# Routed experts in units of two widths: 16 of 512 rows and 7 of 256

## What was changed

An expert's last part, when it has 256 pairs or fewer, goes to a unit of 256 slots. `xg` and `yg` shrink from 23 x 512 to 16 x 512 + 7 x 256 slots, and the routing's arithmetic counts full and odd units for each expert. Units 3, 6, ..., 21 are narrow. A narrow unit has 4 steps: each puts two 128-column pieces of the hidden layer, 256 rows each, side by side in one bank, with two Silus (the biases differ) and twelve products for the output, all to one bank. Both column halves of its rows are turned into one bank. The next unit's weights are split at steps 0, 1, 2 of a narrow unit and step 0 of the one after; a load of W1 waits for the split of the W1 before and no longer for that of W2.

```
+NF = 16
+NROW = NF * 512 + (NU - NF) * 256
+HALF = tuple(range(3, NU, 3))
...
-        steps = [(u, it) for u in range(NUN) for it in range(8)]
+        slots = lambda u: 4 if u in HALF else 8
+        halves = lambda u: 1 if u in HALF else 2
+        steps = [(u, it) for u in range(NUN) for it in range(slots(u))]
+        AT = [sum(map(slots, range(u))) for u in range(NUN + 1)]
+        TURN = [sum(map(halves, range(u))) for u in range(NUN + 1)]
+        late = lambda u, it: it // 2 if u in HALF else it
+        halvings = {}
+        for u in range(NU):
+            for i in range(4):
+                at_ = ((u, 0), (u, 1), (u, 2), (u + 1, 0))[i] if u in HALF else (u, 2 + i)
+                halvings.setdefault(at_, []).append((u + 1, i // 2, i % 2))
...
                     if u >= 2:
+                        e.wait_ge(s_split, 4 * (u - 1) - 2)
+                    e.dma_start(rview[0], w1a[v].rearrange("a (k p) e -> p (a k) e", p=P)).then_inc(s_w1, 16)
+                    if u >= 2:
                         e.wait_ge(s_split, 4 * (u - 1))
-                    e.dma_start(rview[0], w1a[v].rearrange("a (k p) e -> p (a k) e", p=P)).then_inc(s_w1, 16)
                     e.dma_start(rview[1], w2a[v].rearrange("a (k p) e -> p (a k) e", p=P)).then_inc(s_w2, 16)
...
-                e.activation(HF[q % 2][:], wbank("h", q)[:], ACT.Silu, bias=BU[i][:, it:it + 1]).then_inc(s_hf, 1)
+                for a in range(2 if u in HALF else 0):
+                    sl = slice(256 * a, 256 * a + 256)
+                    t = e.activation(HF[q % 2][:, sl], wbank("h", q)[:, sl], ACT.Silu, bias=BU[i][:, 2 * it + a:2 * it + a + 1])
+                if u not in HALF:
+                    t = e.activation(HF[q % 2][:], wbank("h", q)[:], ACT.Silu, bias=BU[i][:, it:it + 1])
+                t.then_inc(s_hf, 1)
...
-                if u in weights and it == 2:
+                if u in weights and it == late(u, 2):
...
-                if u in weights and it == 4:
+                if u in weights and it == late(u, 4):
...
-                if u1 <= NU and it in (2, 3, 4, 5):
-                    m, half = (it - 2) // 2, it % 2
+                for kind, k, c in turned_halves(q):
+                    if kind == "t":
+                        low_rows(k, c)
+                for u1, m, half in halvings.get((u, it), ()):
                     h_, l_ = WB[u1 % 2][2 * m], WB[u1 % 2][2 * m + 1]
                     if half == 0:
                         e.wait_ge((s_w1, s_w2)[m], 16 * u1)
                         if u1 >= 2:
-                            e.wait_ge(s_ob, 8 * (u1 - 1))
+                            e.wait_ge(s_ob, AT[u1 - 1])
                         e.tensor_copy(h_[:], rview[m]).then_inc(s_split, 1)
                     else:
-                        e.wait_ge(s_split, 4 * u + 2 * m + 1)
+                        e.wait_ge(s_split, 4 * u1 - 3 + 2 * m)
                         e.tensor_tensor(l_[:], rview[m], h_[:].bitcast(F32), ALU.subtract).then_inc(s_split, 1)
...
-                    c_ = slice(it * P, (it + 1) * P)
-                    n = 0
-                    for wt_, xt_ in ((W1h, xh_), (W1h, xl_), (W1l, xh_)):
-                        for k in range(2):
-                            t = e.matmul(bk[:], wt_[:, k, c_], xt_[k], start=(n == 0), stop=(n == 5))
-                            n += 1
+                    for a in range(3 - halves(u)):
+                        c_ = slice((it * 2 + a) * P, (it * 2 + a + 1) * P) if u in HALF else slice(it * P, (it + 1) * P)
+                        n = 0
+                        for wt_, xt_ in ((W1h, xh_), (W1h, xl_), (W1l, xh_)):
+                            for k in range(2):
+                                t = e.matmul(bk[:, a * wide:(a + 1) * wide], wt_[:, k, c_], xt_[k], start=(n == 0), stop=(n == 5))
+                                n += 1
...
                     for b2 in range(2):
+                        to, row = (ob[0], 2 * it + b2) if u in HALF else (ob[b2], it)
                         for j in range(2):
                             c_ = slice((2 * b2 + j) * P, (2 * b2 + j + 1) * P)
                             for m, (ht, wt_) in enumerate(((hh, W2h), (hl, W2h), (hh, W2l))):
-                                t = e.matmul(ob[b2][:, j * D:(j + 1) * D], ht[:, c_], wt_[:, it, :],
-                                             start=(it == 0 and j == 0 and m == 0), stop=(it == 7 and m == 2), skip_group_check=True)
+                                t = e.matmul(to[:, j * D:(j + 1) * D], ht[:, c_], wt_[:, row, :],
+                                             start=(row == 0 and j == 0 and m == 0), stop=(row == 7 and m == 2), skip_group_check=True)
```

More of the change, by code:

```diff
@@ L19 @@
 NU = 23
+NF = 16
+NROW = NF * 512 + (NU - NF) * 256
+NZ = (NROW + 511) // 512
+HALF = tuple(range(3, NU, 3))
+INDEX = tuple(u - len([w for w in HALF if w < u]) if u not in HALF else NF + HALF.index(u) for u in range(NU))
 class Count:
@@ L77, in program @@
         md = nc.dram_tensor("md", [NSEQ, P, 2, 4, 16], F32, kind="Internal").ap()
-        xg = nc.dram_tensor("xg", [NU * 512, D], F32, kind="Internal").ap()
-        yg = nc.dram_tensor("yg", [NU * 512, D], F32, kind="Internal").ap()
+        xg = nc.dram_tensor("xg", [NROW, D], F32, kind="Internal").ap()
+        yg = nc.dram_tensor("yg", [NROW, D], F32, kind="Internal").ap()
         sd = nc.dram_tensor("sd", [P, NT, D], F32, kind="Internal").ap()
@@ L134, in program @@
         cin = sbt("cin", [P, NT, 8])
-        uc = sbt("uc", [P, 8])
-        ui = sbt("ui", [P, 8])
+        nfull, nhalf, odd, sfull, sodd, edge, shift = (sbt(k, [P, 8]) for k in ("nfull", "nhalf", "odd", "sfull", "sodd", "edge", "shift"))
+        ceil_ = sbt("ceil", [P, 16])
+        ceili = sbt("ceili", [P, 16], U32)
+        joi = sbt("joi", [P, 24], I32)
+        jo = sbt("jo", [P, 24])
+        ek = sbt("ek", [P, 24])
         sf = sbt("sf", [P, NT])
@@ L167, in program @@
                                      "idf", "pd", "m1", "m2", "ms", "cnts", *[f"scan{x}" for x in range(8)],
-                                     *[f"uc{x}" for x in range(8)], "ui", "jf", "ej0", *[f"ej{x}" for x in range(1, 8)], "eid", "ub",
-                                     "pos0", "pos1", "pos2", "pos", "p1a", "p1", "p2", "f1m", "f1", "sl1", "f2m", "f2", "sl2"])
+                                     "lim", "over", "full", "half", "odd", "sfull", "sodd", "jf", "jh", "jo", "jcf", "ej0", "jco", "ek", "ej1", "ej", "eid",
+                                     "edge", "xf", "start", "xo", "xs", "sh0", "sh1",
+                                     "pos0", "pos1", "pos2", "past", "past2", "pos3", "pos", "p1a", "p1", "p2", "f1m", "f1", "sl1", "f2m", "f2", "sl2"])
         r_act = Count(sem("r_act"), ["exp", "p2"])
@@ L286, in zeros @@
                 for u in units:
[L287 to L288 removed]
+                    to = xg[u * 512:min(u * 512 + 512, NROW), :].rearrange("(a p) d -> p a d", p=P)
+                    e.dma_start(to, zt[:].rearrange("p (a m) -> p a m", a=1).to_broadcast(list(to.shape))).then_inc(s_xgz, 16)
             e.wait_ge(*a_dve.at("zt"))
@@ L329, in sp_a @@
             sums(1)
-            zeros(*range(16, NU))
+            zeros(*range(16, NZ))
             for n in range(NSEQ):
@@ L363, in sp_a @@
             e.wait_ge(s_row, 16 * 8)
-            e.wait_ge(s_xgz, 16 * NU)
+            e.wait_ge(s_xgz, 16 * NZ)
             e.wait_ge(s_bu[0], 16)
@@ L398, in pool_a @@
             e.iota(eji[:], pattern=[[1, 24]], base=0, channel_multiplier=0).then_inc(s_const, 1)
+            e.iota(joi[:], pattern=[[-1, 24]], base=NU - 1, channel_multiplier=0).then_inc(s_const, 1)
+            e.iota(ceili[:], pattern=[[256, 16]], base=0, channel_multiplier=0).then_inc(s_const, 1)
             e.wait_ge(*a_act.at("ced"))
@@ L605, in route @@
                 elif q == 8:
+                    over = idf[:].rearrange("p n f -> p (n f)")[:, 0:128].rearrange("p (x k) -> p x k", k=16)
+                    e.wait_ge(s_const, 20)
+                    e.tensor_copy(ceil_[:], ceili[:]).then_inc(R, 1)
+                    e.wait_ge(*r_dve.at("lim"))
                     e.wait_ge(*r_dve.at("scan7"))
[L607 to L610, removed]
@@ L611, in route @@
-                    e.wait_ge(*r_dve.at("uc7"))
-                    e.tensor_tensor_scan(ui[:], ones[:, 0:8], uc[:], 0.0, ALU.mult, ALU.add).then_inc(R, 1)
+                    e.tensor_tensor(over, cin[:, NT - 1, :].rearrange("p (x k) -> p x k", k=1).to_broadcast([P, 8, 16]),
+                                    ceil_[:].rearrange("p (x k) -> p x k", x=1).to_broadcast([P, 8, 16]), ALU.is_gt).then_inc(R, 1)
+                    e.wait_ge(*r_dve.at("over"))
+                    pair = over.rearrange("p x (k two) -> p x two k", two=2)
@@ new lines, in route @@
+                    e.tensor_reduce(nfull[:], pair[:, :, 1, :], AX.X, ALU.add).then_inc(R, 1)
+                    e.tensor_reduce(nhalf[:], pair[:, :, 0, :], AX.X, ALU.add).then_inc(R, 1)
```

(127 more changed lines are left out.)

7 lines of the change are left out of this document (2 added, 5 removed).

## What the kernel has to compute

```
gate = softmax(gelu(xn @ Wr1 + br1) @ Wr2 + br2)      # 4096 rows, 8 experts, the top 2 are used
for each row and each of its 2 experts e:
    y_e = silu(xn @ We1[e] + be1[e]) @ We2[e] + be2[e]   # 256 -> 1024 -> 256
ffn = sum_e weight_e * y_e + (silu(xn @ Ws1 + bs1) @ Ws2 + bs2)
x   = x + s * silu(ffn)
```

## Baseline

| | |
|---|---|
| median of 3 runs | 2437.52 us |
| profiled execution, time | 2445.92 us |
| profiled execution, span | 2443.9 us |
| PE busy | 2266.9 us (93%) |
| DVE busy | 1923.1 us (79%) |
| ACT busy | 1684.9 us (69%) |
| POOL busy | 1380.6 us (56%) |
| granted clock of TensorE, mean | 0.97 |

### One profiled run, no edit

The page is one execution under the profiler, slowest core; times in us unless marked ns, Lnnn a source line. Parts: engine busy times, 40 slices in busy tenths (PEclk is TensorE's granted clock), DMA queues, the critical chain, the costliest instruction groups (busy, mean ns, idle before and its releaser), DMA issues.

```text
span 2443.9 us, 37844 instructions
## 1 busy us (share of the span) xinstructions
PE 2266.9 (93%) x12828; PEld 1849.0 (76%) x12828; DVE 1923.1 (79%) x3084; ACT 1684.9 (69%) x2750; POOL 1380.6 (56%) x807
## 2 busy tenths in 40 slices
PE   6789998999999999998798999999999999999987
PEld 4789987999999998886567767667576666776766
DVE  5687675676666765676999989989889999898995
ACT  6766634565555555666778787787778887878774
POOL 0103451111111114412988988989889988898895
PEclk8899999999999999998899999999999999999988
DMA  8524564656566565533565655665556556565563
GB/s 286 113 47 104 124 179 151 212 196 220 205 207 211 198 221 163 164 125 129 166 205 181 200 171 184 197 201 184 171 183 231 165 191 206 183 199 171 184 207 99
DMA packets 240862, 435.78 MB, mean 178 GB/s; under 512 B 35137, under 2 KB 122881, under 8 KB 240658
## 3 DMA queue, kind: packets, MB, share of 16 engines
q1 hardware_dynamic: 234514, 416.37, 53.4%
q0 software_dynamic: 6144, 16.79, 2.1%
HBM read 355.44 MB, written 77.63 MB: 177 GB/s over the span
## 4 chain that ended last, share of the span: by engine, by line
PE 58%; DVE 16%; ACT 7%; issue 7%; DMA 6%; POOL 4%; SPq 1%; POOLq 1%; DVEq 0%; ACTq 0%
PE pb L1560 14%; PE pb L1534 14%; DVE pb L2013 7%; PE pb L2325 4%; PE pb L2330 4%; DVE UU L2019 3%; PE pb L947 2%; PE pb L2240 2%; PE pb L2351 2%; PE pb L2224 2%; DMA XB<-xnd 2%; PE pb L2293 2%; PE pb L2249 2%; DMA CC<-bcd 2%; POOL UU L1938 1%
## 5 line engine op out<-in xcount | busy, mean ns | idle before, releaser
L1938 POOL TENSOR_TENSOR UU<-dx,BB 128x1024 f32<-128x1024 f32 x256 | 612.6, 2402 | 114.4 <-DMA BB<-bcd 85.7
L2150 ACT ACTIVATE pb<-dt,al 128x512 f32<-128x512 f32 x512 | 339.9, 686 | 151.3 <-DVE UU L2019 149.8
L1453 DVE TENSOR_TENSOR HL<-HF,HH 128x512 fp32r<-128x512 f32 x248 | 195.7, 789 | 255.6 <-ACT HH L1358 255.6
L2019 DVE TENSOR_TENSOR UU<-pb,CC 128x512 f32<-128x512 f32 x512 | 351.4, 686 | 23.7 <-DMA CC<-bcd 6.4
L1354 ACT ACTIVATE HF<-pb,BU 128x512 f32<-128x512 f32 x248 | 171.0, 690 | 282.9 <-PE pb L1534 282.8
L2013 DVE TENSOR_TENSOR_SCAN pb<-pb,hs,UU 128x512 f32<-128x512 f32 x256 | 328.5, 1283 | 10.6 <-ACT pb L2150 8.4
L1308 POOL TENSOR_TENSOR clo_b<-craw_b,chi_b 128x1024 fp32r<-128x1024 f32 x22 | 68.2, 3099 | 467.6 <-ACT chi_b L1366 467.6
L2013 DVE TENSOR_TENSOR_SCAN pb<-pb,UU 128x512 f32<-128x512 f32 x256 | 312.9, 1222 | 8.8 <-ACT pb L2150 7.8
L2325 PE MATMUL pb<-HAh,WH 128*128 128x512 f32 x1024 | 280.3, 416 | 11.0 <-DVE dt L1994 9.1
L1560 PE MATMUL pb<-W2h,HH 128*128 128x256 f32 x992 | 287.3, 290 | 0.0
L1560 PE MATMUL pb<-W2l,HH 128*128 128x256 f32 x992 | 280.3, 283 | 0.0
(11 more groups left out here) (311 smaller groups left out, 4912.3 us busy)
## 6 DMA issues: line engine op xcount, KB each, us to landing
WH<-fhd SPq DMA_DIRECT2D x176, 512.0 KB, 3.5
BB<-bcd SPq DMA_DIRECT2D x256, 256.0 KB, 4.7
CC<-bcd SPq DMA_DIRECT2D x256, 256.0 KB, 4.9
raw<-in_w1a SPq DMA_DIRECT2D x23, 1024.0 KB, 5.2
raw<-in_w2a SPq DMA_DIRECT2D x23, 1024.0 KB, 7.7
xg<-zt SPq DMA_DIRECT2D x23, 512.0 KB, 8.4
TM<-xg SPq DMA_DIRECT2D x23, 512.0 KB, 8.8
yg<-YO SPq DMA_DIRECT2D x23, 512.0 KB, 3.2
```

What stands on the lines that cost most here:

```text
L1453: e.tensor_tensor(HH[q % 4][1][:], HF[q % 2][:], HH[q % 4][0][:].bitcast(F32), ALU.subtract).then_inc(s_hl, 1)
L1938: e.tensor_tensor(ubuf(n)[:], dx[p][:], BB[n % 3][:].rearrange("p (a m) -> p a m", a=1).to_broadcast([P, 2, 512]), ALU.mult).then_inc(p_u. ...
L2019: e.tensor_tensor(uu[:, c, :], abank(n, c)[:], CC[n % 3][:], ALU.mult).then_inc(v_mu.sem, 1)
L2150: e.activation(abank(n, c)[:], dt[p][:, c, :], ACT.Exp, scale=al1[:, 2 * p + c, s:s + 1]).then_inc(c_a.sem, 1)
```

## Measured

New time over old: 0.9759, so faster.

The changed kernel takes 2380.27 us (median of 8 runs, 2376.41 to 2382.91) beside 2438.09 us for the kernel before (8 runs): a ratio of 0.9759, 95% interval 0.9746 to 0.9772, or 57.8 us less. A later repeat gave 0.9727 (0.9710 to 0.9743).

The account below looks back on a forecast made before the run. TensorE, busy without gaps, was taken to set the units' pace. Seven narrow units give back 80.9 us, less 3 us of waits and 2 us of routing: net 76 us, so 2361 us, range 2353 to 2381.

Parts of the forecast that it names:

- The work removed: Seven narrow units on TensorE: four 2.86 us steps and half the turning, 11.88 us for 23.43, giving back 80.9 us in all.
- the allowance for waits: Narrow units: most VectorE delay hidden before TensorE; about 0.5 us lost per narrow unit, 3 us in all.
- a first cast that waits until the products of the unit before are done: VectorE in a narrow unit: its first cast waits for the previous unit's last products; covered by about 0.5 us per unit.
- a nearly full VectorE: VectorE in narrow units: estimated load 10 to 11 us within 11.9 us, including 7.0 us halving a full set of weights.
- VectorE's slack by HL alone: In narrow units HL must reach TensorE about 3 us after it is ready, so most VectorE delay is hidden.
- The 2 us for the routing arithmetic: Longer routing arithmetic was allowed to cost 2 us, taken off the gain.
- The rival, late weights: Weight loads could land so late that narrow units last like wide ones: 2440 us; chances within 0.2% 0.03, slower 0.02.

## Review

### Why the prediction was right in direction and 19 us too low

The prediction was 2361 us, 76 us less, in a range of 2353 to 2381. Measured were 2380.27 us, 57.8 us less: inside the range by 0.7 us. That it held is partly luck, as the waits described below were allowed for at less than a quarter of their size. Against the 76 us the traces show 10.4 us lost in the units and 5.5 us in a longer first stage, and 2.6 us gained in the rest of the span; the last 5 us or so are that the profiled execution of the kernel before was 8 us above its median, and that of the change 3 us.

- **The work removed was right, and it is the main cause of the result.** TensorE set the pace of the units with no gap, and a narrow unit has four steps in place of eight. The prediction put 80.9 us on the seven, with 2.86 us for a narrow step. Where nothing waits, such a step measured 2.88 us, and in a kernel with the waits taken away (GpSimd's subtraction cut from 1024 to 64 columns in narrow units, and W1h waiting only for the products that read its buffer) the 23 units took 457.04 us against 537.75 us before, 80.7 us less. With the waits they took 470.25 us, 67.5 us less.

- **The step that failed is the allowance for waits: "about 0.5 us a narrow unit, 3 us in all".** It was 470.25 - 457.04 = 13.2 us, 1.9 us a narrow unit. The prediction named two ingredients, a first cast that waits until the products of the unit before are done and a nearly full VectorE, but left GpSimd out, and it judged VectorE's slack by HL alone, with about 3 us to spare. It missed W1l, the remainder of the next unit's first weights: it is issued at the second of four steps and read at the first step of the next unit. With W1l held up, HL lost its slack too: in the unit shown it was ready to run at 597.11 us and ran at 601.54, 4.4 us later.

- **The cause of the waits is a chain of two.** W1h, the rounded copy of those weights, waits 2.35 us for products that do not read its buffer; because of that, W1l comes up just after GpSimd has begun its subtraction for the second layer's weights, and waits for it: 3.90 us in place of 2.28. TensorE then waits at the end of the narrow unit and again for the HL behind W1l, 0.81 + 0.51 us in each. With GpSimd's operation cut from 1024 to 64 columns, and W1h as late as ever, the 23 units went from 470.25 to 458.33 us; with GpSimd whole and W1h released by the products that do read its buffer, to 457.23 us; with both, to 457.04 us. Breaking either link is enough.

- **The same stretching stood in the profile before and cost nothing there.** The kernel before has such a subtraction in nearly every unit, and in the unit at 600 us an HL beside it took 1.83 us in place of 0.69:

```profile
608.92 3.10 POOL L1308 TENSOR_TENSOR clo_b<-craw_b,chi_b 128x1024 fp32r<-128x1024 f32 x1 [20.33 <-ACT chi_b L1366]
...
610.74 1.83 DVE L1453 TENSOR_TENSOR HL<-HF,HH 128x512 fp32r<-128x512 f32 x1 [0.99 <-ACT HH L1358]
```

  In a wide unit W1l is split at the fourth of eight steps, five steps ahead of its reader; in a narrow one at the second of four, three steps ahead.

- **The 2 us for the routing arithmetic fits what was measured, which does not tell it from nothing.** The arithmetic alone, with wide units, gave a ratio of 1.0007 (0.9993 to 1.0021), and its first stage was 0.4 us longer than before. The first stage was 7.5 us longer in the first trace of the change, and 1.9 to 4.9 us longer in five more executions with the same first stage; what makes the part beyond the arithmetic isn't shown. These executions differ in the clock as well, and whether the clock is the cause or follows from waits isn't shown: from 250 to 300 us the first trace of the change was granted 0.93, while the kernel in which GpSimd subtracts only 64 columns was granted 1.00 there, and one chunk of the recurrence (VectorE's updates of XS at 287.44 and 327.42 us, and at 285.05 and 321.65 us) took 39.98 and 36.60 us. Windows of the first and of the second (busy of TensorE, its weight loads, VectorE, ScalarE, GpSimd; clock, DMA share, GB/s):

```profile
250.00:300.00 50.00, 46.80 (x379) 43.95 (x378) 34.49 (x93) 33.56 (x90) 19.52 (x21) 0.93 0.48 112
```

```profile
250.00:300.00 50.00, 48.27 (x421) 45.78 (x421) 35.43 (x94) 36.68 (x97) 21.85 (x24) 1.00 0.53 121
```

- **The rival, late weights, did not come.** It said that transfers at a share of 0.61 would make a narrow unit as long as a wide one. The share rose to 0.66 and 228 GB/s, and the loads still landed at a median of 7.6 us, those of W1 at 7.2 in place of 5.2. VectorE did wait for seven of them, 24.7 us in all. But with GpSimd's subtraction cut to 64 columns and that load issued earlier the wait was gone and the units were no shorter (459.02 us, against 458.33 us with the cut alone).

- **What stays open:** the ratio was 0.9759 in the first runs and 0.9727 in the later ones. In the traces of these two the first stage differs by 5.3 us, which is the right size, but no trace shows the first stages of the other timed runs. The last steps of the wide units behind the narrow ones gave back 3.06 us in a wait for XTL; that GpSimd's later start there is the cause is read from the traces alone.

### What to carry to other kernels

When units get shorter, list for every operation of the helping engines the step that reads its result, and measure slack from there: an operation once per unit keeps its length while its time to the deadline shrinks (here W1l's, from five steps to three). Look at whether a wait names what really reads the buffer; a wait that is too broad and harmless can move an operation into another engine's way. Where an operation's longest duration is well above its median, find out what runs beside it before the schedule tightens.

### What the runs showed of the hardware

- Where both work on operands in SBUF, VectorE and GpSimd do not slow each other in part in these traces: one waits until the other has finished. With GpSimd first, W1l ended 2.28 us after about the end of GpSimd's operation (3.90 us in all); with W1l first by 0.27 us, W1l took 2.28 us and GpSimd 4.28 us in place of 2.4 to 3.1. An operation of VectorE with one of its two inputs in PSUM was not held up (XTL took 0.68 us at 595.92 us, beside GpSimd). The Trainium skill, page "SBUF — State Buffer", section "SBUF: two separate sides", says that of a VectorE operation with two SBUF inputs and a GpSimd operation that reads SBUF whichever starts first has the shared ports for the whole instruction, and the other blocks; these traces agree, 3.90 us and 4.28 us.
- The clock granted to TensorE in the first stage differed between executions of the same instructions: from 50 to 100 us it was 0.63 and 0.76 in two executions of the change, and the units' first product came at 397.03 and 391.73 us. Which of the two follows from the other isn't shown.
